# Experts chosen from the logits, gates taken later, block rows ahead of late weights

### What does this kernel compute?

```python
xn = _layernorm(x)
s = hyena(xn)                                   # projection, short filter, long convolution
h = gelu(xn.reshape(-1, 256) @ wg1 + bg1, approximate=False)
logits = h @ wg2 + bg2                          # (4096, 20)
probs = softmax(logits)
top_vals, top_idx = top_k(probs, 2)
gates = zeros.at[arange(N)[:, None], top_idx].set(top_vals)
y = sum over e of gates[:, e] * (xf @ We[e] + be[e])
out = x + s * silu(y)
```

### What does the change do?

Five things. The experts are found from the logits (less their maximum) and not from the probabilities; the exponentials, their sum and the two largest gates come in a new step after the ranks. For the last batch, TensorE does all four projections ahead of the transposes for the router, the router's products with the high part begin before the low part is there, and the last quarter of the forward transform comes after the block tables' product, with 26 instead of 16 idle products behind it. VectorE does the first half of the short filter ahead of the split. Biases 2 and 3 are no longer loaded ahead of the blocks. SyncE loads blocks 0 to 2, ScalarE 3 to 5, SyncE then 6 to 11, and only behind block 11 come biases 2 to 4, the last two pieces of the experts and the output bias.

```diff
@@ biases ahead of the blocks
-            for quarter in (1, 2, 3):
-                load_biases(sp, quarter)
+            load_biases(sp, 1)
@@ TensorE, new
+            def route_hidden_last(b):
+                pe.wait_ge(S["xn2T_hi"], b + 1)
+                n = 0
+                for i, j in ((HI, HI), (LO, HI), (HI, LO)):
+                    if j == LO:
+                        pe.wait_ge(S["xn2T_lo"], b + 1)
+                    for c in range(CC):
+                        last = pe.matmul(PS[:, 7, :], Wg1[:, i, c, :], xn2T[:, j, c, :], start=n == 0, stop=n == 5)
+                        n += 1
+                last.then_inc(S["hg_ps"], 1)
@@ TensorE, end of the attention
-            project(pe, 0, (0, 1))
+            project(pe, 0, range(4))
             route_transposes(B - 1)
-            project(pe, 0, (2, 3))
-            for c in range(CC):
-                route_hidden(B - 1, B, c)
+            route_hidden_last(B - 1)
             route_logits(B - 1)
             transposes(pe, 0)
             counts(B - 1, 3)
             pe.wait_ge(S["counts_in"], B)
-            forward(pe, 0)
+            pe.wait_ge(U["v2_lo"], 1)
+            pe.wait_ge(U["vx_sb"], 4)
+            for part in range(3):
+                transform_part(pe, v2, part, part // 2, part % 2, U["vf_ps"])
             pe.wait_ge(r_pool, 1)
             pe.wait_ge(r_dve, PLAN_STEPS)
...
+            transform_part(pe, v2, 3, 1, 1, U["vf_ps"])
-            for n in range(16):
+            for n in range(26):
@@ VectorE, choice
                 if part == 0:
-                    dve.wait_ge(S["lge_sb"], b + 1)
-                    route_step(dve, b, 3, dve.tensor_reduce(out=small[:, 1, :], in_=lge[:, :, :], op=ALU.add, axis=AX.X))
-                    route_step(dve, b, 4, dve.reciprocal(small[:, 2, :], small[:, 1, :]))
-                    route_step(dve, b, 5, dve.tensor_tensor(lg[:, :, :], lge[:, :, :],
-                                                       small[:, 2, :].unsqueeze(2).to_broadcast([P, NT, NE]), ALU.mult))
+                    dve.wait_ge(S["lg_in"], b + 1)
+                    dve.memset(idle_v[:, 0:1], 0.0)
+                    for t in range(NT):
+                        last = dve.max(out=top8[:, t, :], in_=lg[:, t, :])
...
+            def route_gates(b):
+                dve.wait_ge(S["lge_sb"], b + 1)
+                route_step(dve, b, 13, dve.tensor_reduce(out=small[:, 1, :], in_=lge[:, :, :], op=ALU.add, axis=AX.X),
+                           wait=False)
+                for t in range(NT):
+                    last = dve.max(out=top8[:, t, :], in_=lge[:, t, :])
+                route_step(dve, b, 14, last)
+                route_step(dve, b, 15, dve.reciprocal(small[:, 2, :], small[:, 1, :]))
+                route_step(dve, b, 16, dve.tensor_tensor(
+                    gates[:, bass.ds(NT * b, NT), :], top8[:, :, 0:TOPK],
+                    small[:, 2, :].unsqueeze(2).to_broadcast([P, NT, TOPK]), ALU.mult))
@@ VectorE, end of the attention
+            short_filter(dve, 0, (1,))
             split_x1(B - 1)
-            short_filter(dve, 0)
+            short_filter(dve, 0, (2,))
...
             split_v_low(dve, 0)
+            route_gates(B - 1)
             block_tables()
@@ SyncE, experts
+            for n in range(HALF):
+                load_block(sp, n, rows[n])
+            for i in range(1, NI):
+                rows = rows_of_blocks(mybir.EngineType.SP, RING * i, RING * i + RING)
+                for u in range(RING):
+                    n = RING * i + u
+                    load_block(sp, n, rows[u], after=n - AHEAD + 1)
+                    if n == AHEAD - 1:
+                        load_biases(sp, 2)
+                        sp.dma_start(bo2b[:, :], bo2.partition_broadcast(P)).then_inc(U["wo_in"], 16)
+                    if n == AHEAD:
+                        load_biases(sp, 3)
+                    if n == AHEAD + 1:
+                        load_experts(sp, 8)
+                    if n == AHEAD + 2:
+                        load_experts(sp, 9)
+                    if n == AHEAD + 3:
+                        load_biases(sp, 4)
@@ ScalarE, experts
-                load_block(act, 1, row)
+                for n in range(HALF, RING):
+                    load_block(act, n, rows[n - HALF])
```

More of the change, by code:

```diff
@@ L443, in transformed, with short_filter @@
                                PS[:, n, :], ACT.Copy).then_inc(U["vf_sb"], 1)
-        def short_filter(dve, b):
-            for k in (1, 2):
+        def short_filter(dve, b, taps=(1, 2)):
+            for k in taps:
                 for m in range(CC):
@@ L643, in ranks @@
                 within = PS[:, bank, 0:NE * NT].rearrange("p (t e) -> p t e", t=NT)
-                route_step(dve, b, 12, dve.tensor_tensor(
+                route_step(dve, b, 8, dve.tensor_tensor(
                     rank[:, :, :], within, next_row[:, :].unsqueeze(1).to_broadcast([P, NT, NE]), ALU.add))
                 for k in range(TOPK):
-                    route_step(dve, b, 13 + k, dve.tensor_tensor(
+                    route_step(dve, b, 9 + k, dve.tensor_tensor(
                         onehot[:, k, :, :], onehot[:, k, :, :], rank[:, :, :], ALU.mult), wait=k > 0)
@@ L652, in ranks @@
                 for k in range(TOPK):
-                    route_step(dve, b, 15 + k, dve.tensor_reduce(
+                    route_step(dve, b, 11 + k, dve.tensor_reduce(
                         out=posf[:, :, k], in_=onehot[:, k, :, :], op=ALU.add, axis=AX.X), wait=k > 0)
@@ L1530, in route_choice @@
                 if part == 0:
-                    dve.wait_ge(S["lge_sb"], b + 1)
-                    route_step(dve, b, 3, dve.tensor_reduce(out=small[:, 1, :], in_=lge[:, :, :], op=ALU.add, axis=AX.X))
-                    route_step(dve, b, 4, dve.reciprocal(small[:, 2, :], small[:, 1, :]))
-                    route_step(dve, b, 5, dve.tensor_tensor(lg[:, :, :], lge[:, :, :],
-                                                       small[:, 2, :].unsqueeze(2).to_broadcast([P, NT, NE]), ALU.mult))
+                    dve.wait_ge(S["lg_in"], b + 1)
+                    dve.memset(idle_v[:, 0:1], 0.0)
+                    for t in range(NT):
+                        last = dve.max(out=top8[:, t, :], in_=lg[:, t, :])
+                    route_step(dve, b, 3, last)
                 if part == 1:
@@ L1538, in route_choice @@
                     for t in range(NT):
-                        last = dve.max(out=top8[:, t, :], in_=lg[:, t, :])
-                    route_step(dve, b, 6, last)
+                        last = dve.max_index(out=idx8[:, t, :], in_max=top8[:, t, :], in_values=lg[:, t, :])
+                    route_step(dve, b, 4, last)
+                    route_step(dve, b, 5, dve.tensor_copy(chf[:, :, :], idx8[:, :, 0:TOPK]))
+                    dve.tensor_copy(chosen[:, bass.ds(b, 1), :, :].rearrange("p o t k -> p (o t) k"), chf[:, :, :])
                 if part == 2:
[L1542 to L1549, removed]
                     for k in range(TOPK):
-                        route_step(dve, b, 10 + k, dve.tensor_tensor(
+                        route_step(dve, b, 6 + k, dve.tensor_tensor(
                             onehot[:, k, :, :], ramp[:, 0:NE].unsqueeze(1).to_broadcast([P, NT, NE]),
@@ L1626, in attention @@
                 if not first:
-                    for part in range(4):
+                    for part in range(3):
                         route_choice(b - 1, part)
@@ L1634, in attention @@
                         ranks(dve, b - 1, COUNT_BANK[last], part)
+                    route_gates(b - 1)
                 if ahead:
@@ L1967, in half_rows, with rows_of_blocks @@
             return ap.rearrange("(j k p) d -> j p k d", p=P, k=HALF)[n]
-        def row_of_block(eng, block):
-            return eng.value_load(block_row[0:1, block:block + 1], min_val=0, max_val=NROWS - P)
-        def rows_of_turn(engine, i):
+        def rows_of_blocks(engine, lo, hi):
             return nc.values_load_multi_w_load_instructions(
-                block_row[0:1, RING * i:RING * i + RING], engines=[engine], min_val=0, max_val=NROWS - P)[1]
+                block_row[0:1, lo:hi], engines=[engine], min_val=0, max_val=NROWS - P)[1]
         CLAMPED = "block_tables takes the minimum with NE - 1, and the sum it is taken of counts experts"
@@ L1999, in experts_sync @@
             sp.wait_ge(r_tab, 2)
-            rows = rows_of_turn(mybir.EngineType.SP, 0)
+            rows = rows_of_blocks(mybir.EngineType.SP, 0, HALF)
             sp.wait_ge(U["tr"], 1)
             sp.wait_ge(S["sent"], 128 * B)
[L2003 to L2015, removed]
+            for n in range(HALF):
[16 more added lines that the diff above has]
+                        load_biases(sp, 4)
             sp.wait_ge(U["wo_in"], 32)
@@ L2080, in before @@
                 act.wait_ge(r_tab, 2)
-                row = row_of_block(act, 1)
+                rows = rows_of_blocks(mybir.EngineType.Activation, HALF, RING)
```

### What does the profiler show before the change?

One profiled execution on the slowest core, in us unless ns is written; L12 is line 12 of the kernel. 1 busy time (PEld: TensorE's weight loads), 2 busy tenths in 40 slices (PEclk: granted clock), 3 DMA queues, 4 the chain that ended last, 5 costly groups with the idle time before them and its releaser, 6 DMA issues.

```text
span 1015.4 us, 18434 instructions
## 1 busy us (share of the span) xinstructions
PE 943.8 (93%) x5860; PEld 724.5 (71%) x5860; DVE 685.7 (68%) x1451; ACT 468.6 (46%) x871; POOL 360.8 (36%) x605
## 2 busy tenths in 40 slices
PE   8789999999999999999999999987599998999996
PEld 6666876775776776776686676666477787888885
DVE  6474676677677677577677466636367437899998
ACT  5446445555546546536636644632132333344341
POOL 5223212713614613623532541343000024865550
PEclk9899979999999999999999998987799999999999
DMA  8955735634644644634633640067777753444431
GB/s 281 116 156 88 173 132 84 128 145 66 135 155 65 126 157 74 116 134 95 95 137 85 104 146 3 2 220 240 233 221 243 228 187 95 135 141 130 146 108 59
DMA packets 88184, 136.66 MB, mean 135 GB/s; under 512 B 9987, under 2 KB 63939, under 8 KB 86084
## 3 DMA queue, kind: packets, MB, share of 16 engines
q1 hardware_dynamic: 69636, 100.75, 40.6%
q10 hardware_dynamic: 12352, 18.48, 5.4%
q0 software_dynamic: 6144, 16.79, 5.3%
HBM read 79.36 MB, written 55.57 MB: 133 GB/s over the span
## 4 chain that ended last, share of the span: by engine, by line
issue 32%; PE 29%; POOL 17%; DVE 12%; DMA 3%; ACT 2%; SPq 1%; POOLq 0%; DVEq 0%; ACTq 0%
PE PS L2040 7%; POOL PT L1852 6%; POOL slots_in L665 4%; PE PS L1055 3%; POOL h L1835 3%; PE PS L1027 3%; PE PS L1069 3%; DVE tmp L481 3%; PE PS L830 2%; PE PS L317 2%; PE PS L2026 2%; PE PS L373 2%; POOL yg L2268 2%; POOL idle_p L1846 2%; DMA slots_in<-xn,rows_now 1%
## 5 line engine op out<-in xcount | busy, mean ns | idle before, releaser
L1564 DVE TENSOR_REDUCE Mneg<-PS 128x2 f32<-128x1024 f32 (+2 forms) x192 | 195.0, 1043 | 67.5 <-PE PS L1031 66.2
L1319 ACT ACTIVATE PT<-PS 128x512 f32<-128x512 f32 (+1 forms) x384 | 172.6, 529 | 117.9 <-PE PS L1055 116.0
L1846 POOL TENSOR_TENSOR idle_p<-neghalf 128x1 f32<-128x1 f32 x128 | 25.2, 197 | 306.3 <-ACT PT L1319 306.3
L1027 PE MATMUL PS<-ks,qs 96*128 96x256 f32 (+3 forms) x512 | 121.5, 347 | 3.2 <-issue 2.1
L1055 PE MATMUL PS<-qs,ks 96*128 96x512 f32 (+3 forms) x512 | 121.5, 356 | 2.7 <-ACT PT L1319 1.5
L2268 POOL DMA_INDIRECT yg<-slots_out,pos x64 | 93.8, 1465 | 62.6 <-DVE tmq L514 45.1
L1055 PEld LDWEIGHTS PS<-qs,ks 96*128 96x128 f32 x512 | 88.1, 193 | 37.6 <-ACT PT L1319 18.8
L830 PE MATMUL PS<-xnT,Wgu 128*128 128x512 f32 x384 | 103.3, 410 | 5.8 <-DVE h L1507 5.8
L1852 POOL TENSOR_SCALAR_AFFINE_SELECT PT<-PT 128x256 f32<-128x256 f32 x256 | 99.0, 410 | 0.0
L1069 PE MATMUL PS<-PT,V 128*32 128x512 f32 (+3 forms) x1024 | 89.3, 457 | 3.9 <-POOL PT L1852 2.8
L2040 PE MATMUL PS<-Wes,xbT 128*128 x336 | 90.8, 395 | 0.6 <-ACT xbT L2063 0.5
(11 more groups left out here) (241 smaller groups left out, 1601.2 us busy)
## 6 DMA issues: line engine op xcount, KB each, us to landing
qs<-qk_parts SPq DMA_DIRECT2D x96, 128.0 KB
ks<-qk_parts SPq DMA_DIRECT2D x96, 128.0 KB
slots_out<-yb ACTq DMA_DIRECT2D x28, 384.0 KB, 3.4
xb<-slots_in SPq DMA_DIRECT2D x83, 128.0 KB, 2.8
qk_parts<-qhl SPq DMA_DIRECT2D x16, 512.0 KB, 2.7
qk_parts<-khl SPq DMA_DIRECT2D x16, 512.0 KB, 3.1
xn2T_parts<-xn2T SPq DMA_DIRECT2D x8, 1024.0 KB, 4.9
xT<-xn2T_parts ACTq DMA_DIRECT2D x7, 1024.0 KB
```

Of the source, the lines that this page charges most:

```text
L1027: pe.matmul(out, qs[:, hd, P * qt:P * qt + P], ks[:, hd, 0:keys], start=n % a_bank == 0, stop=False, skip_group_check=True)
L1319: act.activation(PT[:, g % 2, j, 512 * n:512 * n + width], PS[:, 4 + n, 0:width], ACT.Exp, scale=SCALE).then_inc(S["exped"], 1)
L1564: dve.tensor_reduce(out=Mneg[:, 0, qt, heads[0]:heads[-1] + 1], in_=all_of, op=ALU.max, axis=AX.X, negate=True).then_inc(S["maxed"], 1)
```

### What were the times without the change?

| | |
|---|---|
| median of 3 runs | 1012.6 us (1011.81 to 1020.62) |
| the profiled execution | 1017.12 us, span 1015.4 us |
| TensorE busy (PE) | 943.8 us, 93% |
| VectorE busy (DVE) | 685.7 us, 68% |
| ScalarE busy (ACT) | 468.6 us, 46% |
| GpSimd busy (POOL) | 360.8 us, 36% |
| TensorE's granted clock, mean | 0.962 |
| granted clock, 690 to 698 us | 0.69 |
| granted clock, 714 to 732 us | 0.78 |

### What was predicted before the run?

One chain of waits from the last batch's attention to the first block rows sets the time, then TensorE bounds the blocks at about 1.09 us each; about 14 us gained less about 4 back gives 1003 us, range 998.5 to 1008.

### Faster or slower?

Faster: a run takes 0.65% less time than it did.

The changed kernel takes 1005.14 us (median of 20 runs) against 1012.44 us; the ratio is 0.9935, with a 95% interval of 0.9912 to 0.9958, so 4 to 9 us less. Runs of one kernel differ by 1 to 2% with the clock that TensorE is granted, so the experiments' times cannot be ranked closely; places are compared inside the traces instead.

The account below looks back on a forecast made before the run.

Parts of the forecast that it names:

- The router: Last batch's chain from normalised rows to ranks: 2.5 us from TensorE's order and 1.2 us from choosing by logits.
- the order: TensorE after the last batch's attention: all projections first, high parts' products before the low part is there; 2.5 us off.
- choosing from the logits: Router's choice: leaves out exponential, sum, reciprocal, product and the copy of the gates; 1.2 us off.
- The landing of the sends: Last indirect send ahead of the expert blocks: two of three bias loads leave the queues during its 6.4 us landing; 2.5 us.
- The wait ahead of block 7: Expert blocks: loading twelve blocks first removes TensorE's 4.6 us wait and three slow blocks' 3.1 us; 7.7 us gained.
- one wait near block 16: Expert blocks: late biases and last pieces behind the block rows cause one wait with slow restart; about 4 us back.
- one rate of 220 to 240 GB/s: Loads behind the block rows: some 6 MB must land in about 23 us at the rates seen around this stretch.
- The loop's part: Gates' new place in every batch: costs the loop's VectorE nothing that ends a wait.
- The strongest way to the other side: Three weight waits each stall TensorE, restarting at 2.15 us a block; all 14 us lost, 1013 us or slightly above.

Follow-up runs that it names:

- the third trace of the old order: The kernel before, old router and TensorE order, with only the new loads of biases, block rows and late weights: 1008.01 us, ratio 0.9899.

### Why was the prediction right in its outcome, and which terms were not?

**Main cause.** The kernel became 0.65% faster (0.42 to 0.88%) because the expert blocks begin sooner and wait less: counted from the last batch's normalised rows, the ranks are done 3.8 us sooner (12.4 instead of 16.2 us), the first block is transposed 5.2 us sooner, and block 16 of the experts is multiplied 7.5 us sooner (55.9 instead of 63.4 us); the time from there to the end is 270.8 and 270.9 us. Each half has a large part in it: with the router's and TensorE's new order alone block 16 came at 58.5 us, with the new loads alone at 57.7, against 63.4 and 64.0 in two traces of before. By total time neither half can be told from the whole change (ratios of 0.989 and 0.990 beside 0.9935). How the 7.5 us divide is not settled: at block 16 the halves are worth 4.9 and 5.7 us, more than the whole, and 1.6 of the 5.7 are ranks that came sooner at the full clock of that trace. Counted to the end they are worth 2.4 and 2.2 us of 7.4 against the first trace of before, and 5.2 and 5.1 of 10.2 against the second, as the stretch behind block 16 varies by 3.4 us among all eight traces taken.

**The forecast** was 1003 us with a range of 998.5 to 1008, from 14 us gained and 4 given back. Term by term, in the two traces:

- The router, forecast at 2.5 us for the order and 1.2 us for choosing from the logits, together 3.7 us, gave 3.8. The choice is worth about that: from the logits less their maximum to the ranks it takes 4.4 us instead of 5.5. The order is worth another 1.1 us at equal clock, and not 2.5: in a trace with the old order in which the clock stayed full behind the rows, the ranks were done at 14.6 us, where the new order has 12.4. The other 1.6 us went with the clock, which was in no term: the old order let TensorE stand idle for 3.23 us ahead of the transposes, and in two of its three traces 0.66 of the full clock was granted in the first 5 us behind the rows, so the eight transposes took 1.92 and 1.97 us instead of 1.09. With the projections first the idle time is 0.51 us, and all five traces of that order have 1.00. That the idle time alone lowers the clock is not shown, since the third trace of the old order had the same 3.23 us and kept 1.00. The Trainium skill, "TensorE: Matmul & The Clock Gate", Part 1 ("The HAM clock gate"), says that the clock follows how busy the array has been and that throttled is its default; two of the three traces of the old order agree, by the 0.66 behind the idle time, and the third does not show it. What set the two apart was not settled: both had a low clock some 15 to 30 us ahead of the rows too (0.50 to 0.92 and 0.66 in stretches of 5 us), which the third had not, and one trace of the new order had such a stretch (0.66, 15 to 20 us ahead) and still 1.00 behind the rows.
- The landing of the sends was forecast to gain 2.5 us because two bias loads no longer leave the queues beside it, and that cause is at most half of it. The last send's packets were through 2.0 to 2.4 us after its issue instead of 6.0 to 6.4. With the old router, moving the two biases away gave 2.0 us (4.0 to 4.4); with the new router and those biases put back it still took only 2.4 to 3.6. It is short in the four traces where the last send is issued ahead of the last early expert piece, which the earlier router makes likely. Where that piece came first, it took 4 us or more, even with the new router and biases 2 to 4 left out (4.4 to 4.8). That this order is the reason is read from the eight traces; no run changed it alone. Of the 4 us only 1.4 arrived: the rows' first load came 3.9 us after the last send's issue instead of 6.7, since SyncE had first to issue its last expert piece and a bias and to load registers (695.27 to 697.13 us); and from that load to the first transposes it then took 4.5 us instead of 3.2.
- The wait ahead of block 7 was forecast to go with its slow restart, 7.7 us, and it went. The return was forecast as one wait near block 16 worth 4 us. This is the term that missed most: TensorE waits 4.48 us ahead of block 10, because the rows of blocks 12 to 14 share the queue with 1.6 MB of late weights, and then runs two blocks at 2.13 instead of 1.09 us, 6.6 us in all. The forecast reckoned with one rate of 220 to 240 GB/s; the DMA engines moved 219 GB/s at a share of 0.68 from 701.8 to 712.0 us and then 376 at a full share in the wait, so the late weights came bunched around the rows that were needed, which one rate for the whole stretch hides. A start at full clock gave about 1.4 us that was in no term, as TensorE stood idle 1.3 us ahead of the first block and not 5.8.

So the start brings 5.2 us, and the stretch from the first block to block 16 takes 25.6 instead of 27.9 us, 2.3 us less: 7.5 us where 10 were forecast. That the sum came out so near is partly luck: the landing brought 1.1 us less and the new wait took 2.6 us more than forecast, while the clock behind the rows (1.6 us, which filled up the router's term) and the start at full clock (1.4 us) were in no term.

**What holds the rest back** is the bytes that the DMA engines move while the first blocks run. In the wait ahead of block 10 the DMA engines' share is full, at 376 GB/s. With 1.5 MB of biases left out no wait over 0.2 us was left between blocks 3 and 16, and block 16 came at 53.4 us instead of 55.9, though the blocks began 1.8 us later. With two biases loaded ahead of the blocks again the wait ahead of block 10 went, but the first block came 3.0 us later and block 16 at 56.7 us; with the two on ScalarE's queue the first block came 4.4 us later and block 16 at 57.2. In both a new wait of some 2 us came ahead of block 9, for the store of the first three blocks' results: it landed 7.3 and 7.1 us after its issue, and VectorE, whose result has room for six blocks, cannot go on before. More room there was not tried. The Trainium skill, "DMA: Bandwidth & Descriptors", section "Issuing engines are not separate DMA queues", states that DMAs of all issuing engines run on the same 16 DMA engines, so that another issuer saves only issue time. The traces agree: the first block's transposes came 8.6 us after their rows' issue with the biases on the other queue, and 4.5 us without.

**The loop's part**, the gates taken after the ranks in every batch, moves nothing: a round takes 79.00 us before and 78.94 us after.

The strongest way to the other side, a stall at each of three weight waits that gives all back, did not come: one wait of rows came instead, and where that was taken away a wait for a store.

### What carries over to other kernels?

Loads that are moved off a wait are only free if the DMA engines have room where they land: sum the bytes from the stage's start to each block that needs them, the stores of finished blocks too, and read the share of the DMA engines in that stretch, before counting the old wait as gained. A chain that is shortened on one engine is cashed only as far as the next issuer is ready: look at what the queue that starts the next stage does in the time that is to be saved (here pieces waited for one by one, and register loads). Compare two traces by marks inside them and not by their spans: here 9.7 of 17.1 us lay ahead of the changed end.

### What did the runs show of the hardware?

- Behind an idle time of 3.23 us on TensorE the granted clock was 0.66 over 5 us in two of three traces and 1.00 in the third, with the same code at that place.
- Eight indirect sends of 128 KB keep their pace on GpSimd (one per 1.27 us) whatever the other queues hold, but the last one's packets end between 2.0 and 6.8 us after its issue, with the shorter times (up to 3.6 us) where it was issued ahead of the last early expert piece, and the longest (6.0 us and more) where three biases were issued ahead of it too.
- Loading six block rows into registers of SyncE takes 2.8 us between two row loads (715.95 to 718.7 us before the change), and each row load that uses one 0.5 us, so twelve blocks with one such load between them take some 9 us to ask for on one queue.
